# Two adjacency loads in one transfer, in an eight-core graph attention kernel

**Trace summary.** One profiled execution on the slowest core, in us unless ns is written; L12 is line 12 of the kernel. 1 busy time (PEld: TensorE's weight loads), 2 busy tenths in 40 slices (PEclk: granted clock), 3 DMA queues, 4 the chain that ended last, 5 costly groups with the idle time before them and its releaser, 6 DMA issues.

```text
span 853.0 us, 21810 instructions; the slowest of 8 cores (846.6 to 853.0 us)
## 1 busy us (share of the span) xinstructions
PE 724.7 (85%) x9383; PEld 696.7 (82%) x9383; DVE 632.3 (74%) x1097; ACT 661.0 (77%) x723; POOL 159.1 (19%) x215
## 2 busy tenths in 40 slices
PE   1379899887877889899979879999999978898993
PEld 0279799886877879899969869899998978897992
DVE  4499988647576577976776377885989458999887
ACT  2487799866767779888868768978998876998962
POOL 3476411002011120110210020110202012021011
PEclk9999999999999999999999999999999999999997
DMA  8989999999999999999999999999999999999700
GB/s 144 86 75 76 88 84 87 88 87 88 87 88 87 86 88 86 88 87 88 85 87 87 88 88 86 87 82 88 89 87 88 88 87 88 82 89 88 67 2 12
DMA packets 20543, 70.99 MB, mean 83 GB/s; under 512 B 3552, under 2 KB 3680, under 8 KB 20320
## 3 DMA queue, kind: packets, MB, share of 16 engines
q0 software_dynamic: 18432, 67.12, 93.6%
q1 hardware_dynamic: 1792, 2.43, 0.9%
q10 hardware_dynamic: 224, 0.07, 0.1%
HBM read 270.66 MB, written 0.26 MB: 318 GB/s over the span
## 4 chain that ended last, share of the span: by engine, by line
DMA 37%; PE 31%; DVE 19%; ACT 7%; issue 5%; SPq 1%; POOL 0%; DVEq 0%; POOLq 0%
DMA adj_sb<-adj_t 34%; PE acc L592 29%; ACT minus_sb L731 7%; DVE plus_sb L855 4%; DVE minus_sb L848 3%; DMA w_t_sb<-w_t 3%; DVE stage L910 2%; DVE sum_part L1141 1%; PE acc L636 1%; DVE plus L1031 1%; DVE stage L913 1%; DVE stage L896 1%; DVE w_pair L1127 1%; DVE stage L909 0%; DVE stage L870 0%
## 5 line engine op out<-in xcount | busy, mean ns | idle before, releaser
L731 ACT ACTIVATE minus_sb<-u_rows,uv 128x1024 int8<-128x1024 f32 (+1 forms) x576 | 562.7, 1045 | 96.6 <-PE acc L592 85.7
L592 PE MATMUL acc<-plus,plus_sb 128*128 128x195 bf16 x4480 | 438.1, 251 | 82.9 <-DVE plus_sb L855 79.1
L592 PEld LDWEIGHTS acc<-plus,plus_sb 128*128 128x128 fp8e4 x4480 | 384.8, 98 | 105.2 <-issue 98.6
L592 PE MATMUL acc<-minus,minus_sb 128*128 128x130 f16 x4544 | 314.1, 222 | 0.0
L592 PEld LDWEIGHTS acc<-minus,minus_sb 128*128 128x128 fp8e4 x4544 | 287.5, 98 | 0.5
L848 DVE TENSOR_TENSOR minus_sb<-minus_sb,adj_sb 128x1024 int16<-128x1024 int16 x224 | 162.7, 729 | 130.8 <-DMA adj_sb<-adj_t 123.8
L855 DVE TENSOR_TENSOR plus_sb<-adj_sb,minus_sb 128x1024 int16<-128x1024 int16 x224 | 158.3, 708 | 21.1 <-PE acc L592 20.7
L408 POOL DMA_DIRECT2D adj_sb<-adj_t x112 | 58.1, 522 | 583.1 <-DVE plus_sb L855 564.7
L731 ACT ACTIVATE minus_sb<-u_rows,other_uv 128x1024 int8<-128x1024 f32 x48 | 51.9, 1141 | 11.8 <-PE acc L592 7.6
L848 DVE TENSOR_TENSOR minus_sb<-minus_sb,own_adj 128x1024 int16<-128x1024 int16 x60 | 47.3, 795 | 4.5 <-ACT minus_sb L731 4.4
L855 DVE TENSOR_TENSOR plus_sb<-own_adj,minus_sb 128x1024 int16<-128x1024 int16 x56 | 39.6, 708 | 9.9 <-PE acc L592 9.8
(11 more groups left out here) (176 smaller groups left out, 394.4 us busy)
## 6 DMA issues: line engine op xcount, KB each, us to landing
adj_sb<-adj_t POOLq DMA_DIRECT2D x112, 512.0 KB, 28.7
own_adj<-adj_t POOLq DMA_DIRECT2D x16, 512.0 KB, 16.5
x_sb<-x_rows SPq DMA_DIRECT2D x1, 1024.0 KB, 15.0
x_sb<-x_rows SPq DMA_DIRECT2D x1, 768.0 KB, 9.2
x_sb<-x_rows SPq DMA_DIRECT2D x1, 256.0 KB, 6.0
out<-stage SPq DMA_DIRECT2D x1, 256.0 KB, 2.9
a_row<-a_row ACTq DMA_DIRECT2D x1, 64.0 KB, 7.6
w_ext<-w SPq DMA_DIRECT2D x2, 16.0 KB, 11.4
```

Of the source, the lines that this page charges most:

```text
L592: ins = nc.tensor.matmul(acc[:, bank + b // per_bank, place:place + cols], masks[:, j, column:column + P], parts[:, first + j, :, :].rearr ...
L731: ins = nc.scalar.activation(rows_view(t, minus_slot(t))[:, j, :], row, ACT.Sign, bias=v)
```

**Starting point.**

| | us |
|---|---|
| median of 3 runs | 852.32 |
| lowest, highest | 851.84, 854.45 |
| the profiled execution's own time | 854.84 |
| its span on the slowest core | 853.0 |
| spans of the 8 cores | 846.6 to 853.0 |
| PE, DVE, ACT, POOL busy in the span | 724.7, 632.3, 661.0, 159.1 |

**Reference program.**

```python
# layer 0 (layer 1 first multiplies by W, has slope 0.01 and ends in elu)
wh1 = h @ a[:D, :]
wh2 = h @ a[D:, :]
e = wh1 + wh2.T
e = jnp.where(e > 0, e, ALPHA * e)
scores = jnp.where(adj > 0, e, MASK_VAL)
attention = jax.nn.softmax(scores, axis=1)
h_prime = attention @ h
return jax.nn.relu(h_prime)
...
x = _layernorm(x + _L0_gnn_ref(x, adj, L0_gnn_a), axis=-1)
x = _layernorm(x + _L1_gnn_ref(x, adj, L1_gnn_W, L1_gnn_a), axis=-1)
```

**Change tried.** A transfer now brings loads n and n + 1 for even n up to 124 (`own_adj` and the ring both take pairs, the ring three of them); loads 126 and 127 stay single. A partition's row in HBM is 32 KB, the two loads' rows side by side, and 8192 bytes are written to it; the host lays the adjacency out for that. A pair of ring slots is refilled when VectorE has used both of its loads, and VectorE waits for the transfer that holds the load that it needs. In the start the second load of each pair goes out with the first, in the place where the first was issued.

```diff
+SINGLE = GROUPS * BATCHES - 2
+
+def transfer_of(n):
+    return n // 2 if n < SINGLE else SINGLE // 2 + n - SINGLE
...
             def load(n):
-                if n >= LOADS:
-                    pool.wait_ge(adj_loaded[n % LOADS], 16 * (n // LOADS))
+                loads = 2 if n < SINGLE else 1
+                transfer = transfer_of(n)
+                if transfer >= LOADS:
+                    pool.wait_ge(adj_loaded[transfer % LOADS], 16 * (transfer // LOADS))
...
                 if n < BATCHES:
-                    to = own_adj[:, n, :, :]
+                    to = own_adj[:, n:n + loads, :, :]
                 else:
-                    to = adj_sb[:, n % ADJ_SLOTS, :, :]
+                    to = adj_sb[:, n % ADJ_SLOTS:n % ADJ_SLOTS + loads, :, :]
                     if n >= BATCHES + ADJ_SLOTS:
-                        pool.wait_ge(masks_ready, last_step_of_batch(n - ADJ_SLOTS) + 1)
-                pool.dma_start(to.rearrange("p j i -> p (j i)").bitcast(FP8),
-                               adj_t[n * P:(n + 1) * P, :].rearrange("(k e) x -> e k x", e=16))\
-                    .then_inc(adj_loaded[n % LOADS], 16)
+                        pool.wait_ge(masks_ready, last_step_of_batch(n + loads - 1 - ADJ_SLOTS) + 1)
+                pool.dma_start(to.rearrange("p a j i -> p (a j i)").bitcast(FP8),
+                               adj_t[n * P:(n + loads) * P, :].rearrange("(k e a) x -> e k (a x)", e=16, a=loads))\
+                    .then_inc(adj_loaded[transfer % LOADS], 16)
...
             load(0)
             pool.wait_ge(a_loaded, 16)
             multiply_u(0, GB)
-            load(1)
 
             pool.wait_ge(x_loaded[-1], 16)
             load(2)
...
-            load(3)
             multiply_u(U_CUTS[0], U_CUTS[1])
             load(4)
-            load(5)
...
-            loads_after = {1: (6,), 2: (7,), 3: (8, 9), 4: (10, 11), 5: (12, 13), 6: (14,),
-                           7: range(15, GROUPS * BATCHES)}
+            loads_after = {1: (6,), 3: (8,), 4: (10,), 5: (12,), 6: (14,),
+                           7: (*range(BATCHES, SINGLE, 2), SINGLE, SINGLE + 1)}
...
                 if kind == "rows" and s * SB % JB == 0:
                     load = load_of(t)
-                    dve.wait_ge(adj_loaded[load % LOADS], 16 * (load // LOADS + 1))
+                    dve.wait_ge(adj_loaded[transfer_of(load) % LOADS], 16 * (transfer_of(load) // LOADS + 1))
```

More of the change, by code:

```diff
@@ L1306 @@
         adj_t[-1] = halves.reshape(BATCHES * P, JB * GN)
+        loads = adj_t.reshape(GROUPS * BATCHES, 16, P // 16, JB * GN)
+        in_hbm = np.empty((GROUPS * BATCHES * P, JB * GN), adj_t.dtype)
+        in_hbm[0:SINGLE * P] = loads[0:SINGLE].reshape(SINGLE // 2, 2, 16, P // 16, JB * GN)\
+            .transpose(0, 3, 2, 1, 4).reshape(SINGLE * P, JB * GN)
+        in_hbm[SINGLE * P:] = loads[SINGLE:].transpose(0, 2, 1, 3).reshape(2 * P, JB * GN)
         rolled = x.reshape(GROUPS, GN, F)[order]
@@ L1309 @@
             "x_rows": np.ascontiguousarray(rolled.reshape(BLOCKS, P, F).transpose(1, 0, 2)),
-            "adj_t": np.ascontiguousarray(adj_t.reshape(GROUPS * BATCHES, 16, P // 16, JB * GN).transpose(0, 2, 1, 3))
-            .reshape(GROUPS * BATCHES * P, JB * GN),
+            "adj_t": in_hbm,
             **shared,
```

**Effect.** The kernel now needs 3.8% more time.

The kernel with the change takes 886.67 us (median of 4 runs, 881.16 to 887.24) against 852.11 us: ratio 1.0385, 95% interval 1.034 to 1.043, so 34.6 us slower. Its profiled execution took 887.24 us, its slowest core's span is 885.4 us.

A forecast was written before the change was run, and what follows sets the result against it. The prediction took the stream of adjacency loads, plus a tail left alone, to bound the kernel. It summed 852.3 - 6 (packets) - 2 (start) + 2 (ring) = 846 us, range 836 to 858.

The forecast's parts named there:

- What bounds the kernel: From 106 to 800 us: the stream of adjacency loads keeps the DMA engines busy; the end is its end plus an unchanged tail.
- The packets' overhead, minus 6 us: In the load queue: half as many packets move the same bytes; worth 38 us or nothing, entered as a 6 us gain.
- by bytes alone: In the load queue: a packet's time goes by its bytes only, so halving the packets is worth nothing; held likelier.
- The start, minus 2 us: Before the ring: load 15 goes out with load 14, saving up to 6 us; delayed x and small weights leave 2 us gain.
- The ring, plus 2 us: In the ring of three pairs: refills wait until both loads are used, thinning the queue's reserve after an own pass; 2 us lost.
- The way to slower that the prediction named: Start and ring: x delayed 6 us, DMA idle 1 us at each of four own passes, no packet gain: 862 us; slower 0.21.

**Why the prediction was wrong.**

The forecast was a gain of 6 us, to 846 us; the change cost 34.6 us.

**The main cause.** The change costs in two places that add up. With pairs in the first 16 loads alone the kernel was 1.68% slower (14.4 us), with pairs in the ring alone 2.09% (17.5 us), and the product, 3.81%, is close to the 3.85% of the whole. In the first place four small weight transfers wait behind adjacency transfers of double length. In the second, loads that are waited for and refilled in pairs leave the DMA engines without work behind the own passes, and leave VectorE behind the stream when it ends. The profiled executions show the parts (us, median of the eight cores; the landing is that of the last adjacency load, by the DMA records of the trace):

| | ring's first issue | from there to the last landing | from there to the end |
|---|---|---|---|
| kernel before | 105.1 | 701.4 | 42.8 |
| the change | 120.4 | 711.2 | 48.5 |
| pairs in the first 16 loads alone | 119.3 | 704.7 | 42.9 |
| pairs in the ring alone | 104.2 | 715.4 | 48.6 |
| single loads, VectorE waits for both of a pair | 104.7 | 700.2 | 48.5 |
| single loads, two slots refilled together | 104.3 | 703.8 | 42.3 |

**What bounds the kernel: right for the stream, wrong for what follows it.** The prediction read from a DMA share of 1.01 to 1.02 that the stream of loads sets the end, and the idle time of the DMA engines does reach it: 0.58 of the stretch from 42 to 85 us used instead of 0.93, and, with pairs in the ring alone, 0.72 to 0.74 instead of 1.00 to 1.01 behind two own passes. But it also said that the change leaves the tail behind the stream alone, as the last two loads stay single. The tail grew by 6 us in every kernel in which VectorE waits for pairs, and in no other. With that wait as the only edit the last load landed when it had before, at 810 us, and VectorE came to it 5 us late, with the load before it still to work off.

**The packets' overhead, minus 6 us: nothing.** Half as many packets moved the same 86 to 87 GB/s wherever the queue was full. With each pair cut into two transfers of the old size, and the order and waits of the change kept, the ratio was 1.0208; with long transfers in the ring and an undisturbed start it was 1.0209. The DMA records show why: a packet of 4096 bytes written took 0.78 us on average, one of 8192 bytes 1.53 us, and the 16 extra packets of a transfer carry 4 bytes each and took 0.02 us, nowhere near a mean packet. The forecast itself had held "by bytes alone" to be likelier and yet entered 6 us. The Trainium skill ("DMA: Bandwidth & Descriptors", section "Bandwidth") advises to batch DMAs to 1 MiB or more for efficiency. Here a transfer read 2 MB and wrote 512 KB before the change and twice as much after it, with others queued behind it, and the rate stayed at 87 GB/s written: the measurement shows no gain.

**The start, minus 2 us: plus 14 us. This is the step with the wrong sign.** The prediction followed the adjacency loads (one of them goes out earlier) and named a delay of x and the small weights without pricing it from the chain. The chain of the kernel before has the row: the last weight transfer takes 26.3 us from issue to landing, for 16 KB, and TensorE's first work on the weights waits for it. In the kernel after it takes 40.9 us, that work begins at 46.5 instead of 32.0 us, and the ring's first load goes out at 120.7 instead of 106.7 us. With the pair cut into two transfers, about as early and with as many bytes, the work began at 30.5 us; with the weights issued ahead of most of x and the transfers left long, the weights landed after 3.0 us and the ring began at 102.1 us. So it is the length of a transfer that the small ones wait for. The Trainium skill ("DMA: Bandwidth & Descriptors", section "Queues, rings and completion order") says that each DMA engine takes turns between the queues that have work, a whole packet of descriptors at a time. The two runs agree with it, 14 us come and go with the length alone; whether a turn is one row or a transfer's whole share on an engine is not told by them.

One core of the kernel after shows the other side. GpSimd's first issues of the ring and TensorE's first matmul on the weights, on that core:

```profile
105.03 1.60 POOL L418 DMA_DIRECT2D adj_sb<-adj_t  x3
```
```profile
30.84 0.58 PE L552 MATMUL acc<-a_sb,w_t_sb 64*128 64x2 f32 x2 [13.91 <-DMA w_t_sb<-w_t]
```

There the weights came at 30.8 us, as before the change, and the core's span was 859.9 us, where the other seven took 873.7 to 885.4 us. Why this core was spared is open. Its first pair was issued at 7.95 us, 2.8 us later than on the slowest core, but that is not enough: with pairs in the first 16 loads alone, three cores issued theirs at 7.8 to 8.1 us and had the weights only at 43.3 to 45.2 us. So long transfers held back weights issued behind x on 15 of the 16 cores of these two executions.

**The ring, plus 2 us: plus 17.5 us. Half of the mechanism was named, and its size was off by a factor of nine.** The prediction saw that a pair of slots is refilled only when both loads are used. It did not see that VectorE must also wait for both to land, and of the two rules that one costs more: with single loads and that wait alone the kernel was 0.99% slower (8 us), with the joint refill alone 0.33% (3 us). The prediction took the 28.7 us from issue to landing as a reserve of nearly five loads in the queue and let it cover the own passes. But that reserve was read from the kernel before, with its own rules. Under either rule alone the median went down to about 23 us. And the need went up: behind the first own pass the time between two refills grew from 22 to 30 us, as the first slot comes free only with the second. With the reserve below the need the queue ran dry: with pairs in the ring alone, a share of 0.72 over 30 us is 9 us on the slowest core, the same again behind the second long own pass, 2 us behind a later one. Over the eight cores the stream took 14 us longer, and the longer tail adds 6 us.

**How far the cause goes.** Joint landing alone cost 0.99%, joint refill alone 0.33%, both 2.09%, so more than a third of the ring's loss appears only when both hold. By the table the tail belongs to the joint landing alone, while the stream is hardly longer under either rule (1 us less, 2 us more) and 14 us longer under both. That the second rule draws on what the first has left of the reserve fits the gaps and the shares, but is argued, not shown. A ring of more pairs was not tried.

**The way to slower that the prediction named,** x held back 6 us by the longer packets and 1 us at each of four own passes, 862 us, had both places right and the tail not at all. It had the wrong transfers in the first (the third part of x landed 17.3 us after issue instead of 15.0, the weights 14.6 us later) and too little in both.

**What to carry to other kernels.**

Before transfers on a busy queue are made longer, look in the chain of waits for small transfers on other queues: one that already takes 26 us for 16 KB may be waiting its turn behind the big ones, and here its wait grew with their length; issue it first. Where the DMA share is at 1.00 and GB/s is flat, do not count on fewer and longer transfers to win anything. Joining ring slots costs reserve twice, since a slot can be used only when its neighbour has landed, and refilled only when its neighbour has been used, and it costs once more at the end, where the work runs that much behind the last landing. Price the reserve at the longest stretch without a refill (here an own pass), not at the average.

**What was not expected of the hardware.**

A 16 KB transfer landed 40.9 us after its issue beside transfers of another queue that wrote 1 MB each, and 24.2 us after it when the same bytes were queued as transfers of 512 KB; issued a few microseconds earlier, ahead of them, it landed in 3.0 us.
